# Value products of four heads issued together, with a ring of eight turned heads and evenly dealt projection pieces

### What is the reference?

```python
def self_attention(x):                      # cross attention: causal, keys and values of the context
    Q, K, V = (split_heads(x @ W.T + b) for W, b in ((Wq, bq), (Wk, bk), (Wv, bv)))
    scores = einsum('bhqd,bhkd->bhqk', Q, K) / sqrt(32) + prior
    attn = softmax(scores, axis=-1)
    out = einsum('bhqk,bhkd->bhqd', attn, V)
    return merge_heads(out) @ Wo.T + bo
x = layernorm(x + self_attention(x))
x = layernorm(x + cross_attention(x, ctx_1024))
x = layernorm(x + mixture_of_experts(x))
```

### What does the change do?

`pe_values` multiplies four heads at once instead of one. It is called in every fourth slot, after the last of the four heads has been copied, and for each half of the keys it issues the four heads' products one after the other, head j into quarter j of the bank. `probs_t` holds eight heads instead of two. The first copy of each four on VectorE, and ScalarE's one copy of each four, wait for the four that used the same place. `pv_done` counts fours. The output, projection and value pieces are dealt by cost over slots 2 to 15 in one order. The padding in front of a later tile is shortened, because `probs_t` now lies behind it.

```diff
@@
+T_RING = 2 * HC
-OUT_SLOTS = (2, 5)
+FIRST_SLOT = 2
@@ def fill_slots(nxt, with_output):
-    rest = [p for p in pieces if p[0] in ("p", "v")]
+    rest = [p for p in pieces if p[0] in ("p", "v", "o")]
     total, done = sum(p[3] for p in rest), 0
-    first = OUT_SLOTS[1] if with_output else OUT_SLOTS[0]
+    open_slots = list(range(FIRST_SLOT, H))
     for what, f, m, cost in pieces:
         if what in ("c", "x"):
             n = TURN_SLOTS[nxt][(what, f)]
-        elif what == "o":
-            n = OUT_SLOTS[0] + (f * 6 + m) * (OUT_SLOTS[1] - OUT_SLOTS[0]) // 24
         else:
-            n = first + done * (H - first) // total
+            n = open_slots[done * len(open_slots) // total]
             done += cost
@@
-        probs_t = sb("probs_t", [T, 2, NT * S], F32, attn)
@@
         for s in (4, 5, 0):
             weights[s] = weight_slot(s, attn)
+        probs_t = sb("probs_t", [T, T_RING, NT * S], F32, attn)
@@
+        def four(i, g):
+
+            return i * (H // HC) + g + 1
@@
-        def pe_values(pe, i, kind, n):
-            unit, slot = divmod(n, 8)
-            c, j = divmod(slot, HC)
-            if slot == 0 and not (isinstance(i, int) and i == 0):
-                pe.wait_ge(att_lo, i * 2 + unit - 1)
-            if slot == 0:
+        def pe_values(pe, i, kind, g):
+
+            unit, c = divmod(g, 2)
+            if c == 0:
+                if not (isinstance(i, int) and i == 0):
+                    pe.wait_ge(att_lo, i * 2 + unit - 1)
                 pe.wait_ge(v_placed[unit], i * 16 + 16)
-            pe.wait_ge(*copies(i, n))
+            for n in (HC * g + HC - 2, HC * g + HC - 1):
+                pe.wait_ge(*copies(i, n))
             for kt in range(NT):
                 q0 = T if cross(kind) and kt == 1 else 0
                 o = turned_at(kind, q0 // T, kt)
-                last = nc.tensor.matmul(value_bank[unit][HD * j:HD * j + HD, c * S + q0:c * S + S],
-                                        values[:, kt, n * HD:n * HD + HD], probs_t[:, n % 2, o:o + S - q0],
-                                        start=kt == 0, stop=kt == NT - 1)
+                for j in range(HC):
+                    n = HC * g + j
+                    last = nc.tensor.matmul(value_bank[unit][HD * j:HD * j + HD, c * S + q0:c * S + S],
+                                            values[:, kt, n * HD:n * HD + HD], probs_t[:, n % T_RING, o:o + S - q0],
+                                            start=kt == 0, stop=kt == NT - 1)
             last.then_inc(pv_done, 1)
@@ def pe_step(pe, i, kinds):
-                if n - LV >= 0:
-                    pe_values(pe, i, kind, n - LV)
-                elif before:
-                    pe_values(pe, i - 1, before, n - LV + H)
+                g, at = divmod(n - LV, HC)
+                if at == HC - 1 and g >= 0:
+                    pe_values(pe, i, kind, g)
+                elif at == HC - 1 and before:
+                    pe_values(pe, i - 1, before, g + H // HC)
@@ def copy_turned(eng, i, kind, n, is_act):
-            if not (isinstance(i, int) and i == 0 and n < 2):
-                eng.wait_ge(pv_done, head(i, n - 2))
+            if n % HC == (HC - 1 if is_act else 0) and not (isinstance(i, int) and i == 0 and n < T_RING):
+                eng.wait_ge(pv_done, four(i, (n - T_RING) // HC))
```

More of the change, by code:

```diff
@@ L232, in decoder_layer @@
             weights[s] = weight_slot(s, attn)
+        probs_t = sb("probs_t", [T, T_RING, NT * S], F32, attn)
         attn.close()
         turning = ExitStack()
-        sb("before_ring", [P, 2 * 4096 + 4096 + 2 * KC * S + 2 * HC * 4 * S + P_RING * NT * S + 2 * NT * S + 2 * NT * D],
+        sb("before_ring", [P, 2 * 4096 + 4096 + 2 * KC * S + 2 * HC * 4 * S + P_RING * NT * S + 2 * NT * D],
            F32, turning)
@@ L634, in attended_split @@
             if is_act:
-                eng.wait_ge(pv_done, head(i, 8 * unit + 7))
+                eng.wait_ge(pv_done, four(i, 2 * unit + 1))
                 if not (isinstance(i, int) and i == 0):
@@ L695, in copy_turned @@
             eng.wait_ge(turned, head(i, n))
-            if not (isinstance(i, int) and i == 0 and n < 2):
-                eng.wait_ge(pv_done, head(i, n - 2))
+            if n % HC == (HC - 1 if is_act else 0) and not (isinstance(i, int) and i == 0 and n < T_RING):
+                eng.wait_ge(pv_done, four(i, (n - T_RING) // HC))
             w = turned_cols(kind)
             if is_act:
-                nc.scalar.activation(probs_t[:, n % 2, 0:w], turn_bank[n % 2][0:T, 0:w], ACT.Copy).then_inc(copied_act, 1)
+                nc.scalar.activation(probs_t[:, n % T_RING, 0:w], turn_bank[n % 2][0:T, 0:w], ACT.Copy).then_inc(copied_act, 1)
             else:
-                nc.vector.tensor_copy(probs_t[:, n % 2, 0:w], turn_bank[n % 2][0:T, 0:w]).then_inc(copied_dve, 1)
+                nc.vector.tensor_copy(probs_t[:, n % T_RING, 0:w], turn_bank[n % 2][0:T, 0:w]).then_inc(copied_dve, 1)
         def act_values(act, s, t):
@@ L974, in place_values @@
         def place_values(sp, s, unit):
-            used = [] if isinstance(s, int) and s == 0 else [(pv_done, head(s - 1, 8 * unit + 7))]
+            used = [] if isinstance(s, int) and s == 0 else [(pv_done, four(s - 1, 2 * unit + 1))]
             wait_alone(sp, (v_copied, s * 2 + 2), *used)
```

### Where does the old version spend its time?

One profiled execution on the slowest core, in us unless ns is written; L12 is line 12 of the kernel. 1 busy time (PEld: TensorE's weight loads), 2 busy tenths in 40 slices (PEclk: granted clock), 3 DMA queues, 4 the chain that ended last, 5 costly groups with the idle time before them and its releaser, 6 DMA issues.

```text
span 1046.4 us, 19777 instructions
## 1 busy us (share of the span) xinstructions
PE 916.4 (88%) x5662; PEld 683.5 (65%) x5663; DVE 634.3 (61%) x2406; ACT 491.2 (47%) x1518; POOL 369.0 (35%) x497
## 2 busy tenths in 40 slices
PE   5699999999999999999999999999988436999700
PEld 5677777777777767777777777776764215888600
DVE  4456575757576667667675666768686663222176
ACT  4466546455555455455545455454562331333212
POOL 0173433333333326243443434345541171000072
PEclk9799999999999999999999999999999556999955
DMA  7655254545355374535455453555621754555466
GB/s 204 159 146 156 64 147 104 145 104 144 102 142 153 101 217 110 125 81 125 115 132 127 112 124 79 132 119 161 183 65 58 296 201 135 175 162 160 123 190 228
DMA packets 76930, 146.71 MB, mean 140 GB/s; under 512 B 13666, under 2 KB 38722, under 8 KB 75618
## 3 DMA queue, kind: packets, MB, share of 16 engines
q1 hardware_dynamic: 67346, 122.08, 44.2%
q0 software_dynamic: 4480, 14.68, 4.2%
q10 hardware_dynamic: 5040, 9.18, 2.3%
HBM read 65.37 MB, written 36.24 MB: 97 GB/s over the span
## 4 chain that ended last, share of the span: by engine, by line
PE 79%; DVE 6%; POOL 5%; issue 3%; DMA 3%; SPq 2%; ACT 2%; POOLq 0%; ACTq 0%; DVEq 0%
PE proj_bank L405 44%; PE value_bank L517 18%; PE turn_bank L502 8%; PE score_bank L490 5%; POOL sorted_rows L1294 3%; POOL gathered L1303 2%; PE proj_bank L436 2%; PE turn_bank L1193 1%; DVE rstd L811 1%; SPq L966 1%; DMA raw_weights<-in_self_v 1%; DVE x2t L1223 1%; SPq L926 1%; DVE newton L810 1%; DMA raw_weights<-in_self_o 1%
## 5 line engine op out<-in xcount | busy, mean ns | idle before, releaser
L688 ACT ACTIVATE probs<-probs,neg_max 112x224 f32<-112x224 f32 (+1 forms) x512 | 229.0, 450 | 109.3 <-DVE neg_max L775 109.0
L517 PE MATMUL value_bank<-probs_t,values 112*32 112x224 f32 (+1 forms) x1024 | 217.0, 335 | 0.6 <-ACT probs_t L700 0.6
L888 POOL TENSOR_TENSOR probs<-probs,recip 112x448 f32<-112x448 f32 x128 | 119.4, 933 | 254.9 <-DVE recip L792 254.9
L775 DVE CUSTOM_DVE_ANT_0 probs<-score_bank,late_bias 112x224 f32<-112x224 f32 (+1 forms) x384 | 126.9, 368 | 104.8 <-PE turn_bank L502 100.8
L885 POOL TENSOR_TENSOR probs<-probs,recip 112x112 f32<-112x112 f32 (+1 forms) x256 | 114.0, 466 | 211.1 <-DVE recip L792 211.1
L405 PE MATMUL proj_bank<-src_x,weights 128*128 128x224 f32 x1152 | 157.7, 287 | 5.4 <-DVE weights L667 4.0
L405 PEld LDWEIGHTS proj_bank<-src_x,weights 128*128 128x128 f32 x1152 | 141.9, 197 | 29.4 <-issue 26.5
L517 PEld LDWEIGHTS value_bank<-probs_t,values 112*32 112x32 f32 x1024 | 91.2, 109 | 78.8 <-ACT probs_t L700 0.8
L502 PE MATMUL turn_bank<-ident,probs 112*112 112x112 f32 x896 | 128.6, 259 | 2.1 <-ACT probs_t L700 1.8
L702 DVE COPY probs_t<-turn_bank 112x448 f32<-112x448 f32 (+1 forms) x192 | 108.0, 563 | 9.7 <-PE value_bank L517 8.7
L405 PE MATMUL proj_bank<-experts,xt 128*128 x420 | 106.8, 404 | 0.7 <-DVE xt L1437 0.7
(11 more groups left out here) (133 smaller groups left out, 1193.8 us busy)
## 6 DMA issues: line engine op xcount, KB each, us to landing
stack<-qk SPq DMA_DIRECT2D x384, 112.0 KB, 2.3
sorted_rows<-in_x SPq DMA_DIRECT2D x7, 1280.0 KB, 7.3
rows_x<-sorted_rows SPq DMA_DIRECT2D x35, 256.0 KB, 3.0
product_rows<-y_out ACTq DMA_DIRECT2D x35, 256.0 KB, 3.5
raw_expert<-in_experts SPq DMA_DIRECT2D x8, 1024.0 KB, 8.5
values<-values_next SPq DMA_DIRECT2D x32, 224.0 KB, 2.8
x_rows<-rows SPq DMA_DIRECT2D x15, 448.0 KB, 3.1
nat_x<-in_x SPq DMA_DIRECT2D x8, 448.0 KB, 3.8
```

Of the source, the lines that this page charges most:

```text
L517: last = nc.tensor.matmul(value_bank[unit][HD * j:HD * j + HD, c * S + q0:c * S + S], values[:, kt, n * HD:n * HD + HD], probs_t[:, n % 2, ...
L688: last = nc.scalar.activation(probs[:, r, qt, 0:w], probs[:, r, qt, 0:w], ACT.Exp, bias=neg_max[:, r, qt:qt + 1], scale=-1.0, accum_out=ro ...
L775: last = nc.vector.tensor_tensor_reduce(probs[:, r, qt, 0:w], score_bank[n % 2][0:T, qt * S:qt * S + w], bias[:, qt, 0:w], -SCALE, -MASKED ...
L888: last = nc.gpsimd.tensor_tensor(probs[:, r], probs[:, r], recip[:, r, :].rearrange("p (a b) -> p a b", b=1).broadcast_to((T, NT, S)), ALU ...
```

### What were the times without the change?

| | |
|---|---|
| time, median of 3 (lowest to highest) | 1048.77 us (1047.46 to 1048.99) |
| span of the profiled execution | 1046.4 us |
| busy: TensorE matmul, weight load | 916.4 us (88%), 683.5 us (65%) |
| busy: VectorE, ScalarE, GpSimd | 634.3 us (61%), 491.2 us (47%), 369.0 us (35%) |
| chain that ended last: PE, DVE, POOL | 79%, 6%, 5% of the span |
| of it, projections (line 405), values (line 517), turns (line 502) | 44%, 18%, 8% |

### What was predicted before the run?

The prediction took TensorE to bound the kernel from about 50 us to 800 us. Its terms summed to 1049 - 100 + 30 = 979 us, stated as 980 us, with a range of 930 to 1036 us.

### Faster or slower?

The kernel now needs 10.4% less time.

| | before | after |
|---|---|---|
| time, median (lowest to highest) | 1048.65 us (1047.46 to 1048.99), 4 runs | 939.12 us (936.52 to 945.16), 4 runs |
| span of the profiled execution | 1046.4 us | 938.2 us |
| TensorE busy / VectorE busy | 916.4 / 634.3 us | 762.1 / 630.9 us |
| last value product starts at | 797.7 us | 686.2 us |

The ratio of after to before is 0.8963, 95% interval 0.8933 to 0.8993. The attention became 111.5 us shorter by the start of its last value product. What follows it takes 252.0 us instead of 248.7 us, so nothing of the gain is there.

What follows compares the result with a forecast made beforehand.

Steps and rivals of the forecast that it cites:

- the largest term: In the attention's value products, overlap of one head's second half with the next head's first half takes away 100 us.
- TensorE sets the pace, and less value work shortens the run: From about 50 us to 800 us TensorE bounds the kernel; shortening its queue there shortens the run; value products hold 200 us.
- Neighbours in different columns run at the same time: Value products of four heads, issued back to back in their own 32 columns, were expected to overlap where neighbours' columns differ.
- Only a factor of two, because starts stay in order and each product is two instructions in the same columns: In the value products, only one head's second half overlaps the next head's first half, which takes away 100 us of 200.
- The even deal changes nothing in TensorE's work: Dealing the projection pieces evenly over the slots leaves TensorE's work as it was; no time was put on it.
- 30 us are given back to waits on VectorE, near the norm: In slots without value work, normalization delays VectorE: 2 us of each of 16 steps turn into waits, 30 us in all.
- The case given one chance in eight: In the value products all four quarters run at once: 150 of 200 us go, 40 us return, near 940 us.
- Slower, because float32 products don't overlap across columns: Four heads' value products form one 3.5 us block; 0.25 us lost at each of 64 gives 1065 us; slower: chance 0.08.

### Why was the prediction right on the side and off in size?

The time fell from 1048.65 to 939.12 us, 109.5 us; 69 us were forecast. The measured time is 41 us below the forecast and 9 us inside the stated range of 930 to 1036 us: the side was forecast from the right cause, but the range held by its width, because the largest term was put at 100 us and was 149 us.

The main cause of the measured 109.5 us is that value products of four heads run at the same time in four 32-column quarters of TensorE. With all four heads written to one quarter, and nothing else different but two clears at the start, the kernel took 1023.0 us; with each in its own quarter it took 940.8 us. That is 82 us. The other 25 us come from issuing four heads together, the larger ring and the even deal; of these only the deal was tried alone, and is worth 13 us by the medians. How the rest divides stays open.

- **TensorE sets the pace, and less value work shortens the run.** Right. Its busy time fell by 154 us and the time by 109.5 us.
- **Neighbours in different columns run at the same time.** Right: 1024 instructions of unchanged length are busy for 57.2 us instead of 217.0 us.
- **Only a factor of two, because starts stay in order and each product is two instructions in the same columns.** This is the step that failed. Four heads take 0.90 us in a self step where one took 0.87 us: the factor is 3.9. With the loops swapped, so that a head's four instructions stand one behind the other in the program, four heads still took 0.91 us and the kernel 940.8 us; strict order would have needed 2.8 us. Four of its instructions had started within 0.1 us, while with all heads in one quarter the second starts 0.21 us after the first. TensorE goes on to an instruction whose quarter is free while an earlier one waits for its own. The term was put at 100 us; 64 groups at 0.90 or 0.70 us are 51 us in place of 200 us, so it was 149 us. The Trainium skill, TensorE: Matmul & The Clock Gate, section "Part 3: Packing small matmuls — row/col tiling", holds that matmuls start and end strictly in the order of the program. The 0.91 us of the swapped loops doesn't fit that, and the measurement decides. No row names the head of a single instruction, so which quarter each start belongs to is inferred from these lengths and starts.
- **The even deal changes nothing in TensorE's work.** Right (762.1 us busy with it, 762.4 us with the old one), but it spares waits, for which the prediction had no term: with the old deal put back the kernel took 952.0 us against 939.1 us, in runs that spread over 10 us.
- **30 us are given back to waits on VectorE, near the norm.** Right in kind, small in size: TensorE's work fell by 46 us more than the span. With one Newton round instead of three in the norm, the changed kernel took 918.3 us, 21 us less; the same cut in the kernel before gave 9 us. The norm's cost is mostly not its own work: one operation on two elements took 2.30 us beside a GpSimd addition of 2.38 us and ended with it. With that addition moved four slots later the kernel took 912.0 us, 27 us less, and TensorE's waits for VectorE's maxima fell from 18.3 to 4.0 us. The 2.16 us of this operation in the trace before was read as its price. It was the price of its neighbours: there it ended at 408.48 us, with the second of two GpSimd operations that ran from 406.30 to 408.45 us.
- **The case given one chance in eight, all four quarters at once, 150 us less work, 40 us given back, 940 us,** is what happened: 149 us less in the value products (154 us in all of TensorE's work), 46 us given back, 939.1 us.
- **Slower, because float32 products don't overlap across columns:** they do overlap, as above. Without it the four heads would have come as a block of 3.5 us. Forced into one quarter they came as a block of 3.14 us, and even that kernel took 1023.0 us, 25 us less than before.

### What carries over to other kernels?

Narrow matmuls (32 output partitions) of different inputs belong next to each other, each in another quarter of the bank. Four heads then cost about as much as one did (0.90 against 0.87 us), in both orders that were tried. The ring in front held eight here, four in use and four being filled; a smaller one was not tried. When the bounding engine's work falls (here by 154 of 916 us), count what the next engine must do in a shortened slot, and look at the operations that last far longer than their size asks: what runs beside them may be what to move.

### What did the runs show of the hardware?

- Float32 products with 112 rows and 32 columns overlap across quarters by a factor of 3.5 in a self step and 3.3 in a cross step when only the quarter differs (3.14 us against 0.91 us, and 2.40 us against 0.73 us, for sixteen). The Trainium skill, TensorE: Matmul & The Clock Gate, section "Part 3: Packing small matmuls — row/col tiling", has 2.38 times for three tiles; no run here has three.
- TensorE starts a product whose quarter is free ahead of earlier ones whose quarter is taken: with a head's four products listed together, four heads take 0.91 us, and four products start within 0.1 us.
- Grouping alone removes TensorE time: sixteen instructions in one quarter take 3.14 us together. Four groups of four among wide products take four times 0.87 us, 3.48 us.
- A VectorE operation with two SBUF inputs of two elements a partition lasts as long as the GpSimd operation beside it: 0.16 us alone, 0.94 us beside 0.94 us, 2.30 us beside 2.38 us. In the changed kernel 11 of 48 such operations had no GpSimd operation beside them and took at most 0.16 us; each of the other 37 took over 0.3 us. The Trainium skill, SBUF — State Buffer, section "SBUF: two separate sides", tells of a port pair that the two engines share and that one of them holds for a whole instruction. These rows agree, and moving the GpSimd operation by four slots gained 27 us.
